# Graph attention and slice-attention mixer: the slice-sum products of a block all stand behind its last adjacency product

## The diff under test

`SLICES` names the step of each of the four slice-sum products of a block. The first two leave steps 27 and 28 and stand with the other two at step 31, behind its adjacency product. Nothing else differs, and the other engines' programs are the same.

```diff
 WEIGHTS = (24, 29)
-SLICES = (27, 28, 31, 31)
+SLICES = (31, 31, 31, 31)
```

## The program it belongs to

```python
# graph layer, x = layernorm(x); h from logmap/expmap and two small products
e = h @ a_att[:F_] + (h @ a_att[F_:]).T
att = softmax(where(adj > 0, e, MASK_FILL), axis=1)
h_prime = att @ h
x = x + expmap0(sigmoid(logmap0(proj(elu(h_prime)))))
# slice attention, x = layernorm(x)
fx = (x @ W_fx.T + b_fx)            # 8 heads of 64
xm = (x @ W_x.T + b_x)
sw = softmax((xm @ W_slice.T + b_slice) / temp, axis=-1)    # 8192 x (8 x 64)
snorm = sw.sum(2)
st = einsum('bhnc,bhng->bhgc', fx, sw) / (snorm + 1e-05)[..., None]
ot = _hydra(st, ...)                # 64 slices only
out = einsum('bhgc,bhng->bhnc', ot, sw) @ out_w.T + out_b
x = x + out
```

## Baseline

| | |
|---|---|
| time, median of 3 (lowest to highest) | 1009.12 us (1007.83 to 1011.01) |
| profiled execution | 1009.62 us, span 1007.9 us |
| busy PE, DVE, ACT, POOL | 93%, 72%, 68%, 21% of the span |
| chain that ended last | PE 69%, DVE 18%, issue 6%, ACT 3%, ACTq 2% |
| DVE reduction of the logits `r<-pair`, idle before 29 of them | 50.7 us, released by PE `pair` |
| DVE mask, idle before 256 of them | 60.3 us, 58.4 of it released by PE `tp` |
| ACT `adjT<-tp`, x512 | 493.5 us busy, 1034 ns each |
| PE slice-sum records `pST<-sw,x1n`, x120 | 59.4 us busy, 598 ns each |
| time between the same row of two blocks in the middle | 46.46 us (slice product at 534.73 and 581.19 us) |

### Profiler output for the unedited kernel

The page is one execution under the profiler, slowest core; times in us unless marked ns, Lnnn a source line. Parts: engine busy times, 40 slices in busy tenths (PEclk is TensorE's granted clock), DMA queues, the critical chain, the costliest instruction groups (busy, mean ns, idle before and its releaser), DMA issues.

```text
span 1007.9 us, 18847 instructions
## 1 busy us (share of the span) xinstructions
PE 934.3 (93%) x5953; PEld 720.0 (71%) x5953; DVE 725.1 (72%) x1469; ACT 682.0 (68%) x1123; POOL 208.9 (21%) x153
## 2 busy tenths in 40 slices
PE   3949999999999999999999999999999986589998
PEld 2925567767777777767777777777777764479998
DVE  2999456696877878696968778787869665534665
ACT  1627669888787878888887978788888864111221
POOL 0037002030322213121303122231313034100000
PEclk9959999999999999999999999999999997757999
DMA  9638979999999999999999999999999931422994
GB/s 282 245 132 296 382 287 405 406 363 409 384 403 387 388 408 387 404 384 409 380 410 386 403 389 393 399 388 401 387 406 387 340 93 52 148 83 85 295 295 139
DMA packets 129890, 328.04 MB, mean 325 GB/s; under 512 B 7848, under 2 KB 46120, under 8 KB 129856
## 3 DMA queue, kind: packets, MB, share of 16 engines
q1 hardware_dynamic: 102400, 301.81, 78.6%
q10 hardware_dynamic: 27456, 25.81, 7.5%
HBM read 302.44 MB, written 25.17 MB: 325 GB/s over the span
## 4 chain that ended last, share of the span: by engine, by line
PE 69%; DVE 18%; issue 6%; ACT 3%; ACTq 2%; POOL 1%; DVEq 0%; POOLq 0%
PE acc L1000 37%; PE pair L1000 13%; PE tp L1073 9%; PE pST L1000 6%; DVE mask L1422 4%; DVE r L1655 3%; PE tp L1329 3%; DVE lg L1657 2%; ACT adjT L883 2%; DVE r L1664 2%; DVE vst L1381 1%; ACTq L750 1%; PE tp L1000 1%; DVE xst L1375 1%; PE pair L1104 1%
## 5 line engine op out<-in xcount | busy, mean ns | idle before, releaser
L883 ACT ACTIVATE adjT<-tp 128x1024 fp32r<-128x1024 uint8 x512 | 493.5, 1034 | 88.0 <-PE acc L1000 58.9
L1000 PE MATMUL acc<-adjT,ghi 128*128 128x512 f32 x1024 | 433.2, 423 | 14.5 <-ACT adjT L883 10.4
L1000 PE MATMUL acc<-adjT,glo 128*128 128x512 f32 x1024 | 402.0, 393 | 0.0
L1422 DVE TENSOR_SCALAR mask<-adj 128x2048 uint8<-128x2048 int32 x256 | 337.9, 1330 | 60.3 <-PE tp L1073 58.4
L1000 PEld LDWEIGHTS acc<-adjT,ghi 128*128 128x128 f32 x1024 | 193.0, 188 | 77.0 <-ACT adjT L883 24.7
L1000 PEld LDWEIGHTS acc<-adjT,glo 128*128 128x128 f32 x1024 | 193.6, 189 | 34.9 <-issue 3.6
L1073 PEld LDWEIGHTS tp<-identb,mask 128*128 128x128 bf16 x2048 | 117.3, 98 | 74.5 <-issue 63.0
L1073 PE MATMUL tp<-identb,mask 128*128 128x128 bf16 x2048 | 159.6, 221 | 2.1 <-DVE flag L1512 2.1
L645 POOL TENSOR_TENSOR sw<-es,r 128x1024 f32<-128x1024 f32 x31 | 80.4, 2592 | 184.1 <-DVE r L1666 184.1
L618 POOL TENSOR_TENSOR c<-c,expo 128x8 f32<-128x8 f32 x16 | 26.2, 1641 | 267.9 <-ACT c L804 267.9
L994 ACT ACTIVATE turned<-tp 128x512 f32<-128x512 f32 x32 | 19.1, 598 | 82.0 <-PE tp L1329 82.0
(11 more groups left out here) (330 smaller groups left out, 954.3 us busy)
## 6 DMA issues: line engine op xcount, KB each, us to landing
adj<-in_adj_dram SPq DMA_DIRECT2D x128, 2048.0 KB, 11.1
slice_weights_scratch<-sw ACTq DMA_DIRECT2D x16, 1024.0 KB, 12.3
swl<-slice_weights_scratch SPq DMA_DIRECT2D x8, 1024.0 KB, 6.0
inT<-slice_weights_scratch SPq DMA_DIRECT2D x8, 1024.0 KB, 6.0
xs<-in_x_dram SPq DMA_DIRECT2D x16, 256.0 KB, 10.3
xin<-in_x_dram ACTq DMA_DIRECT2D x16, 256.0 KB, 14.7
x_scratch<-x ACTq DMA_DIRECT2D x16, 256.0 KB, 10.1
out_dram<-lg SPq DMA_DIRECT2D x16, 256.0 KB, 4.2
```

The lines of the kernel that those rows point to most:

```text
L883: act.activation(adjT[:, n % NAT, :], tp8[m % NTP][:, n % GPM, :], ACT.Copy, bias=-FLOOR)\
L1000: return pe.matmul(out_ap, lhsT, rhs, start=start, stop=stop)
L1422: ts(mask[:, h % NMB, :, :], adjb[q % NBUF].rearrange("p (a h j) -> p a h j", a=TA, h=MPQ)[:, :, h % MPQ, :], 0, FLOOR, ALU.is_gt, ALU.add ...
```

## On the chip

Slower: a run takes 0.86% more time than it did.

| | before | after |
|---|---|---|
| time, median (lowest to highest), 6 runs each | 1009.93 us (1007.83 to 1011.77) | 1018.76 us (1017.25 to 1019.67) |
| ratio, 95% interval | | 1.0086 (1.0070 to 1.0102) |
| span of the profiled execution | 1007.9 us | 1015.9 us |
| time from one block to the next, mid-stream | 46.46 us | 47.03 us |

The change makes the kernel 0.86% slower, 8.8 us by the medians and 8.0 us by the spans.

The account below looks back on a forecast made before the run. The prediction took TensorE to bound the stream nearly everywhere except at step 27, where VectorE and ScalarE do. 0.86 us less 0.22 us leaves 0.64 us a block, 9 us over 14 blocks: 1018 us, range 1013 to 1021 us (8 in 10).

Parts of the forecast that it names:

- its picture: Whole stream: TensorE bounds it nearly everywhere, but from step 17 to step 27's adjacency product the way runs over VectorE and ScalarE.
- step 27's adjacency product keeps its start: At step 27: with the slice product gone, the adjacency product starts when it did; idle time ahead grows to about 1.5 us.
- a slice product costs 0.86 us at step 31: At step 31: two products take 1.71 us, so 0.86 us each; leaving step 28 saves what the second product costs there.
- the boundary gives 0.22 us back: From transposes to next block's first product: the longer row of slice products hides a 0.22 us wait for ScalarE's copy of acc.
- the product leaving the slack: At step 27: the first slice product lies in TensorE's slack; moving it out lengthens the block by 0.86 us before the boundary's return.
- The rival: At the block's end: the long row of slice products costs by itself, holding up acc's copy and next evacuations; no chance given.
- 0.64 us a block: Net cost per block: 0.86 us less the 0.22 us returned at the boundary; 9 us over 14 blocks.
- the counter-case: At step 27: VectorE's chain doesn't hold the product, which starts 0.86 us earlier; only the hidden copy counts, 3 us less, 1006 us.

## Review

### Why the prediction was right, and where its picture was short

Main cause of the measured outcome: the first slice product of each block stood at step 27 in front of a wait of TensorE that was there anyway, and was moved behind it, where only 0.25 us of slack were left for its 0.86 us. That the move across the wait is the cause is shown by two kernels: with the first product alone moved, by one step to 28, and the other three as before, the kernel took 1017.12 us, and with all four at step 31 but the wait taken out of TensorE's way it took 1010.19 us.

The time between two blocks can be cut into four legs, read off the traces at the starts of the same rows (for before: 520.13, 534.32, 544.53, 545.37 and 566.59 us). The last column is the kernel with all four products at step 31 and ScalarE's second exponential at step 28 instead of 27:

| leg, us | before | after | first product alone at step 28 | second alone at step 31 | all four at 31, exponential at 28 |
|---|---|---|---|---|---|
| logits product of step 17 to second exponential | 14.19 | 14.19 | 14.19 | 14.18 | 14.18 |
| second exponential to copy of acc | 10.21 | 10.21 | 10.21 | 10.21 | 10.22 |
| copy of acc to next block's first product | 0.84 | 1.43 | 1.43 | 0.83 | 0.83 |
| that product to logits product of step 17 | 21.22 | 21.20 | 21.20 | 21.21 | 21.23 |
| from one copy of acc to the next | 46.46 | 47.03 | 47.03 | 46.44 | 46.46 |

Only the third leg grew, by 0.59 us. Before, TensorE waited 0.25 us for the copy; after, the copy is done and TensorE still has slice products to do.

- The prediction said that step 27's adjacency product keeps its start and the idle time ahead of it grows from 0.59 to about 1.5 us: it starts 16.21 us behind the logits product of step 17 in both kernels, and the idle time grew to 1.44 us. Right.
- It said that a slice product costs 0.86 us at step 31, and leaving step 28 saves as much: four take 3.43 us, and with the second alone moved to step 31 the kernel took 1011.07 us, ratio 1.0005 (0.9991 to 1.0019). Right.
- It said that the boundary gives 0.22 us back, from the copy of `acc` that ScalarE paces: it gave 0.25 us. Right.
- It said that the product leaving the slack is what costs. The rival, that the long row at the end costs, fell: with the first product alone at step 28, and the row as it was, the kernel took 1017.12 us, ratio 1.0070 (1.0048 to 1.0093). Right.
- It took 0.64 us a block, and over 14 blocks 9 us. Mid-stream a block became 0.57 us longer, by the period. Over the 14 blocks the trace of after fell back by 8.25 us, 0.59 us a block: it is 0.39 us late where the first of them reaches its step 27, and 8.64 us late where the row of slice products of the last one ends (830.07 against 821.43 us). So the term was over-sized by about 0.7 us. In the last block the price comes about in another way: there before shows no wait at step 27, and after waits 0.44 us at step 27 and 0.16 us at step 30 (two neighbouring products with `glo` start 0.90 and 0.62 us apart there, where 0.46 is the usual). Behind the stream the distance of the two traces goes up to 9.5 us and ends at 8.0 us; what moves it there stays open.
- That 1018 us comes so near to the measured 1018.76 us is in part luck: the sum started from 1009.12 us, the median of three executions, where that of six is 1009.93 us, and the 9 us were a little too many (8.8 us by the medians, 8.0 us by the profiled spans).
- The picture fell short in one place. It had step 27's product end the chain over VectorE and ScalarE, and TensorE bound the rest. The chain doesn't end there. It runs on to the copy of `acc`, and the product of step 27 isn't on the ring of before, the closed chain of waits from a row of one block to the same row of the next that sets the period. TensorE had more slack between step 17 and the block's end than the 0.59 us of the label: when the exponential goes to step 28 and the slice products stay, the wait of step 27 leaves as 0.88 us and adds to the 0.25 us at the boundary, 1.13 us in all (1.55 us from transposes to product, where 0.42 is the least). In before the first 0.88 us were fenced off at step 27.
- So the counter-case was priced wrongly. It said that if step 27's product weren't held, the time would be 1006 us, as the boundary's 0.22 us would be gained. With the exponential at step 28, which frees that product, and all four slice products at step 31, the kernel took 1010.19 us, ratio 0.9999 (0.9988 to 1.0010). A shorter way of TensorE to the copy gains nothing while the copy doesn't move. With the exponential at step 28 and the slice products in their old places it took 1009.64 us, ratio 0.9993 (0.9980 to 1.0007): the wait only changed its place.

What isn't settled: which link holds the copy 10.21 us behind the exponential. In the six kernels that were measured it is 10.21 or 10.22 us in this part of the stream, also where the exponential had moved past an evacuation, which fits a chain over VectorE's sums, GpSimd's weights and the store that ScalarE issues for them. In all six the store is issued 0.15 to 0.17 us behind the end of GpSimd's weights, the next evacuation starts 0.92 us behind the store's issue, and the copy 3.64 or 3.65 us behind it. With all four products at step 31 and the exponential at 28, TensorE's last transposes ahead of this evacuation, and the product that frees its buffer, were done 2.9 us and more before it started, so TensorE didn't hold it there. All this is read from rows; no run took a link out, and what fills the 0.92 us, of which the issue is 0.38 us, stays open too. The adjacency transfers, which keep the DMA engines over 90% busy, are no likely rival: of the 60.3 us that VectorE's masks sat idle in before, 58.4 us ended with transposes of TensorE, and none is put down to a transfer.

### What to carry to other kernels

An independent piece of work is free on the side of a wait where it fills idle time, and on the other side costs what doesn't fit into the slack that is left, up to its full time. So before moving it, find the engine's idle times on both sides and ask which piece of work fills each: here 0.86 us moved from a place with room into one with 0.25 us. An engine that is 93% busy needn't be what sets the period: mark one row of each engine in two neighbouring blocks, cut the period into legs, and see which legs don't change when a wait goes away. The Trainium skill, in "Perfetto Trace Analysis", section "Optimization Strategy", advises to find the gaps on the engine that one optimises, and what blocks it there. Here TensorE's repeated gap at step 27 could be closed, and the time stayed (ratio 0.9993, 0.9980 to 1.0007): a gap has to lie on the ring for that to pay.

### What the runs showed of the hardware that wasn't expected

The legs repeat closely: in the middle of the stream it was 14.18 to 14.20 us from the logits product to the exponential, and 10.21 to 10.22 us from the exponential to the copy (10.25 us at most, in the first of the 13 blocks), in six kernels with the exponential and the slice products in different places. The two legs that TensorE takes part in spread more, 1.38 to 1.44 us and 21.20 to 21.24 us from block to block in after and in the kernel with the first product at step 28. So a change of 0.1 us in a leg can be read as one, while the times of whole executions of one kernel spread over 2 to 5 us.

One of VectorE's masks in each block of the middle takes much longer than the others. The summary of the instructions that write or read `mask` in after, between 541 and 547 us, columns shortest, median and longest time in ns:

```profile
L1422 DVE TENSOR_SCALAR mask<-adj x2: 1160/2041/2922, 542.2 to 543.3; 128x2048 uint8<-128x2048 int32 x2
```

The second of the two took 2.92 us where the median of all masks is 1.23 us. It began at 543.3 us, while GpSimd multiplied the second half of the weights (542.50 to 545.16 us), and ended at 546.24 us, 1.08 us behind GpSimd's end. In before it is the same: the two masks end at 541.80 us, 1.07 us behind GpSimd's end. Masks that had begun ahead of such a product of GpSimd, at 535.02 and 542.24 us, took 1.23 and 1.16 us, though it ran beside them. This fits a VectorE that stood still until GpSimd was done and then made the mask, but it is read from the rows alone; nothing was run for it.
